# Routing the first group of tokens inside the attention stage of a two-layer graph and mixture-of-experts kernel

**Trace summary.** One profiled execution on the slowest core, in us unless ns is written; L12 is line 12 of the kernel. 1 busy time (PEld: TensorE's weight loads), 2 busy tenths in 40 slices (PEclk: granted clock), 3 DMA queues, 4 the chain that ended last, 5 costly groups with the idle time before them and its releaser, 6 DMA issues. The chain is left out here.

```text
span 278.6 us, 4712 instructions; the slowest of 8 cores (277.3 to 278.8 us)
## 1 busy us (share of the span) xinstructions
PE 237.3 (85%) x1544; PEld 159.6 (57%) x1544; DVE 197.1 (71%) x614; ACT 154.6 (55%) x267; POOL 108.9 (39%) x120
## 2 busy tenths in 40 slices
PE   2675859989999999999969869977999988793895
PEld 1442535667777676677747624443544534693695
DVE  1856876698898989998947347878578485467433
ACT  1453455646757577767677344653643725962442
POOL 2899704555545353453240160077075051021000
PEclk9998997999999999999999986999999999999599
DMA  6866454216444343680000000000000000000000
GB/s 171 251 208 223 156 171 155 76 78 228 154 151 153 151 151 151 193 263 2 2 0 0 2 1 0 0 2 0 0 4 0 1 0 2 0 1 0 2 0 19
DMA packets 6796, 21.76 MB, mean 78 GB/s; under 512 B 1491, under 2 KB 4214, under 8 KB 4470
## 3 DMA queue, kind: packets, MB, share of 16 engines
q1 hardware_dynamic: 6624, 21.28, 23.0%
q10 hardware_dynamic: 150, 0.20, 0.3%
HBM read 21.35 MB, written 0.13 MB: 77 GB/s over the span
## 5 line engine op out<-in xcount | busy, mean ns | idle before, releaser
L436 POOL TENSOR_SCALAR mask_slot<-slotA 128x1024 bf16<-128x1024 int32 x14 | 50.9, 3634 | 51.3 <-DVE mx L482 51.1
L523 ACT ACTIVATE pT<-bank 128x512 f16<-128x512 f32 x64 | 38.0, 597 | 40.0 <-PE bank L505 39.7
L545 PE MATMUL bank<-pT,v 128*128 128x256 f16 x384 | 51.4, 273 | 0.0
L518 DVE TENSOR_TENSOR pT<-bank,pT 128x512 f16<-128x512 f32 x64 | 42.6, 685 | 11.9 <-ACT pT L523 11.2
L459 PE MATMUL bank<-xT,tT 128*128 128x512 f16 x192 | 47.4, 398 | 0.7 <-DVE xT L325 0.7
L505 PE MATMUL bank<-ident,z 128*128 128x128 f32 x256 | 38.8, 276 | 10.1 <-DVE pT L518 8.1
L545 PEld LDWEIGHTS bank<-pT,v 128*128 128x128 f16 x384 | 37.6, 98 | 3.9
L505 PEld LDWEIGHTS bank<-ident,z 128*128 128x128 f32 x256 | 29.8, 141 | 16.0 <-issue 10.6
L482 DVE CUSTOM_DVE_ANT_0 z<-bank,mask_slot 128x512 f32<-128x512 f32 x56 | 35.2, 683 | 0.6
L814 PE MATMUL bank<-hid_ring,w2a 128*128 128x512 f32 x64 | 34.1, 615 | 1.2 <-DVE hid_ring L803 1.1
L494 ACT ACTIVATE z<-z,neg_max 128x2048 f32<-128x2048 f32 x16 | 31.9, 1993 | 2.6 <-DVE neg_max L486 2.6
(11 more groups left out here) (211 smaller groups left out, 360.6 us busy)
## 6 DMA issues: line engine op xcount, KB each, us to landing
slotA<-in_adj SPq DMA_DIRECT2D x16, 1024.0 KB, 6.1
x<-in_x SPq DMA_DIRECT2D x4, 256.0 KB, 5.3
w1b_raw<-in_w1b SPq DMA_DIRECT2D x1, 1024.0 KB, 10.9
w2b<-in_w2b SPq DMA_DIRECT2D x1, 1024.0 KB, 13.2
raw<-in_w1a SPq DMA_DIRECT2D x1, 512.0 KB, 7.8
w2a<-in_w2a SPq DMA_DIRECT2D x1, 512.0 KB, 7.8
raw<-in_wqkv ACTq DMA_DIRECT2D x1, 192.0 KB, 4.5
out<-x SPq DMA_DIRECT2D x1, 128.0 KB, 1.9
```

What stands on the lines that cost most here:

```text
L436: return eng.tensor_scalar(mask_of(n)[:, cols], adj_slot[:, n % ADJ_RING, cols], 0.0, MASKED, ALU.is_le, ALU.mult)
L518: eng.tensor_tensor(pT16[:, u // 2, keys, 1, rows], src, pT16[:, u // 2, keys, 0, rows], ALU.subtract).then_inc(A.s[f"spilled{q % 2}"], 1)
L523: eng.activation(pT16[:, u // 2, keys, 0, rows], src, ACT.Copy).then_inc(A.s["spilled_hi"], 1)
L545: mm = pe.matmul(bank[6 + w][:, 0:PAIR * P], v16[:, j, s, :], pT16[:, w, j, t, :], start=j == 0 and n == 0, stop=j == TILES - 1 and n == 2)
```

**Starting point.**

| what | value |
|---|---|
| time, median of 3 (lowest to highest) | 280.96 us (280.15 to 281.22) |
| time of the profiled execution | 281.16 us |
| span in the profile, slowest core (all cores) | 278.8 us (277.3 to 278.8) |
| granted TensorE clock, mean of a core | 0.962 to 0.975 |
| TensorE (PE) busy | 237.3 us, 85% |
| VectorE (DVE) busy | 197.1 us, 71% |
| ScalarE (ACT) busy | 154.6 us, 55% |
| GpSimd (POOL) busy | 108.9 us, 39% |
| GpSimd's mask, 128 x 1024, mean of 14 | 3634 ns |
| VectorE's mask, 128 x 1024, mean of 12 (50 to 140 us) | 862 ns |

**Task.**

```python
x = x + elu(softmax(where(adj > 0, q @ k.T / sqrt(d), -9e15)) @ v)   # q, k, v from layernorm(x), 2048 x 128
t = layernorm(x)                                                     # layer 0 experts, 8 of them, top 2
x = x + t + sum_e combine[:, e:e+1] * (gelu(t @ w1[e] + b1[e]) @ w2[e] + b2[e])
Wh = layernorm(x) @ W                                                # layer 1 graph attention
e = leaky_relu(Wh @ a1 + (Wh @ a2).T, 0.2)
x = x + elu(softmax(where(adj > 0, e, -9e15)) @ Wh)
u = layernorm(x)                                                     # layer 1 experts, 8 of them, top 2
x = x + sum_e combine[:, e] * (relu(u @ W1[e] + b1[e]) @ W2[e] + b2[e])
```

**Patch.**

- The norm of group 0 and its logits are made inside the attention stage: statistics in tile 8, GpSimd's part after its mask of tile 11, transpose and split in tile 11, logits in tile 13. They use banks 6 and 7 where those rest. The split tokens go to a place of their own (`xT_early`, over the raw expert weights), since the attention still reads `xT`.
- Steps 1 to 9 of the gate chain stand behind the spills of tile 14, steps 10 to 17 and the cuts behind those of tile 15. The statistics of group 1 follow there too, and GpSimd's part of them comes before the experts.
- The first two hidden products stand before the transposes of tile 15; the gate terms are turned before the last two parts of the values.
- From tile 8 on VectorE masks three eighths of the columns and GpSimd five.
- One of VectorE's tasks of layer 1, the scores of chunk 0, moves from the last group of experts to the one before.
- The last group's two copies go from ScalarE to VectorE; the last bias product comes before a transpose (`last_b_pe`, `own_turn_pe(5)`).
- Around the norm of the own rows TensorE makes 18 and then 4 products that nothing reads.

```diff
         w1a = sb("w1a", [P, 2, EXPERTS, D], f16)
         w1a_raw = raw[:, 4 * D:(4 + EXPERTS) * D].rearrange("p (e d) -> p e d", d=D)
+
+        xT_early = raw[:, 4 * D:4 * D + GW].bitcast(f16).rearrange("p (s n) -> p s n", s=2)
         w2a = sb("w2a", [P, EXPERTS, D])
...
 
 
+        def turned_x(ch, i, g):
+            return xT_early if ch is pre and i == 0 else xT[:, g, :, :]
+
+
         def norm_hi(act, ch, i, g, b, tiles=GROUP):
             held(act, (ch.turned, i + 1))
-            act.activation(xT[:, g, 0, 0:tiles * P], bank[b][:, 0:tiles * P], ACT.Copy).then_inc(ch.hi_done, 1)
+            act.activation(turned_x(ch, i, g)[:, 0, 0:tiles * P], bank[b][:, 0:tiles * P], ACT.Copy).then_inc(ch.hi_done, 1)
 
...
             held(dve, (ch.hi_done, i + 1))
             cols = slice(0, tiles * P)
-            dve.tensor_tensor(xT[:, g, 1, cols], bank[b][:, cols], xT[:, g, 0, cols], ALU.subtract)\
+            kept = turned_x(ch, i, g)
+            dve.tensor_tensor(kept[:, 1, cols], bank[b][:, cols], kept[:, 0, cols], ALU.subtract)\
                .then_inc(ch.lo_done, 1)
...
             sp.dma_start(adj_slot[:, n % ADJ_RING, :], a["adj"][bass.ts(n, P), :]).then_inc(adj_loaded(A, n), 16)
 
-        DVE_COLS, GP_COLS = slice(0, N // 2), slice(N // 2, N)
+        def dve_columns(n):
+            return N // 2 if n < EARLY_STATS else 3 * N // 8
...
             n = GROUP * g + u
             held(dve, *mask_waits(A, g, u))
-            mask_columns(dve, n, DVE_COLS).then_inc(A.s["mask_made"], 1)
+            mask_columns(dve, n, slice(0, dve_columns(n))).then_inc(A.s["mask_made"], 1)
 
...
         def mask_gp(gp, A, g, u):
             held(gp, *mask_waits(A, g, u))
-            mask_columns(gp, GROUP * g + u, GP_COLS).then_inc(A.s["mask_made_gp"], 1)
+            n = GROUP * g + u
+            mask_columns(gp, n, slice(dve_columns(n), N)).then_inc(A.s["mask_made_gp"], 1)
...
                     first_lo_dve(dve, norm_before[c])
                 held(dve, (A.s["scores_ready"], CHUNKS * n + c + 1),
-                     (A.s["mask_made_gp"], n + 1 if c >= CHUNKS // 2 else 0))
+                     (A.s["mask_made_gp"], n + 1 if (c + 1) * GW > dve_columns(n) else 0))
                 dve.tensor_tensor_reduce(z[:, w, c * GW:(c + 1) * GW], bank[c][:, :],
...
 
 
-        def gates_pe(pe, layer, i, g, b, tiles=GROUP):
-            held(pe, (pre.lo_done, i + 1))
+        def gates_pe(pe, layer, i, g, b, *bank_free, tiles=GROUP):
+            held(pe, (pre.lo_done, i + 1), *bank_free)
             gw = (g0, g1)[layer]
...
                 for n, (s, t) in enumerate(SPLIT3):
                     mm = pe.matmul(bank[b][:, u * EXPERTS:(u + 1) * EXPERTS],
-                                   xT[:, g, s, u * P:(u + 1) * P], gw[:, t, :], start=n == 0, stop=n == 2)
+                                   turned_x(pre, i, g)[:, s, u * P:(u + 1) * P], gw[:, t, :],
+                                   start=n == 0, stop=n == 2)
             mm.then_inc(logits_ready, 1)
...
         def gate_dve(dve, layer, i, g, b, k, tiles=GROUP):
             T, M = {n: t[:, 0:tiles, :] for n, t in gt.items()}, {n: t[:, 0:tiles] for n, t in gm.items()}
-            lg = bank[b][:, 0:tiles * EXPERTS].rearrange("p (u e) -> p u e", e=EXPERTS)
             orders = order[:, 0:tiles, :]
...
 
             if k == 0:
+                lg = bank[b][:, 0:tiles * EXPERTS].rearrange("p (u e) -> p u e", e=EXPERTS)
                 after(0, (logits_ready, i + 1))
...
 
         def terms_turn_pe(pe, i, b):
-            held(pe, (gate_cut, TERMS_STEPS * (i + 1)), (terms_made, 6))
+            held(pe, (gate_cut, TERMS_STEPS * (i + 1)), (terms_made, 6), (at[0].s["masked"], CHUNKS * TILES))
             for u in range(GROUP):
...
             m = EXPERTS * g + e
             b = e % HIDDEN_BANKS
-            held(pe, (pre.lo_done, i + 1), (fired, m + 1 - HIDDEN_BANKS))
+            held(pe, (pre.lo_done, i + 1), (fired, m + 1 - HIDDEN_BANKS), (at[0].s["masked"], CHUNKS * TILES),
+                 (split_lo, ROUTED))
             for n, (s, t) in enumerate(SPLIT3):
-                mm = pe.matmul(bank[b][:, :], w1a[:, s, e, :], xT[:, g, t, :], start=n == 0, stop=n == 2)
+                mm = pe.matmul(bank[b][:, :], w1a[:, s, e, :], turned_x(pre, i, g)[:, t, :], start=n == 0, stop=n == 2)
             mm.then_inc(hidden, 1)
...
 
         FIRST_BANK, PRE_BANK, POST_BANK = 3, 7, 6
+
+
+        EARLY_STATS, EARLY_TURN, EARLY_GATES, NEXT_STATS = 8, 11, 13, 15
+        EARLY_STEPS = {14: range(1, 10), 15: range(10, GATE_STEPS)}
+
+
+        def resting(n):
+            pair = n // 2 - 2
+            return 6 + pair % 2, (at[0].s["normed"], PAIR * (pair + 1))
...
                     if g == 0 and u == 0:
                         v_pe(pe, 2)
+                    if last and u == GROUP - 1:
+                        hidden_pe(pe, 0, 0, 0)
+                        hidden_pe(pe, 0, 0, 1)
                     for q in range(QUARTERS):
...
                         if there:
                             values_pe(pe, A, pair, w, QUARTERS * (u % 2) + q, PAIR * QUARTERS)
-                        if last and u == GROUP - 1 and q == 1:
-                            norm_turn(pe, pre, i, FIRST_BANK, (A.s["masked"], CHUNKS * TILES))
+                        if q == 1 and GROUP * g + u == EARLY_TURN:
+                            norm_turn(pe, pre, i, *resting(EARLY_TURN))
+                        if q == 1 and GROUP * g + u == EARLY_GATES:
+                            gates_pe(pe, 0, i, 0, *resting(EARLY_GATES))
                     if g == 0 and u == 0:
...
                         t_pe(pe, u + 1)
             pairs = TILES // PAIR
-            hidden_pe(pe, 0, 0, 0)
-            hidden_pe(pe, 0, 0, 1)
-            gates_pe(pe, 0, i, 0, FIRST_BANK)
             turn_back_pe(pe, A, pairs - 2, 0)
...
             values_pe(pe, A, pairs - 1, 1, 1, 4)
             hidden_pe(pe, 0, 0, 2)
+            terms_turn_pe(pe, i, FIRST_BANK)
             values_pe(pe, A, pairs - 1, 1, 2, 4)
             values_pe(pe, A, pairs - 1, 1, 3, 4)
             hidden_pe(pe, 0, 0, 3)
-            terms_turn_pe(pe, i, FIRST_BANK)
+            spread_pe(pe, 0, 0)
             turn_back_pe(pe, A, pairs - 1, 1)
-            spread_pe(pe, 0, 0)
...
                     if not (last and u + 2 >= GROUP):
                         mask_dve(dve, A, g + (u + 2) // GROUP, (u + 2) % GROUP)
-                    if last and u == GROUP - 1:
-                        norm_lo(dve, pre, i, 0, FIRST_BANK)
+                    n = GROUP * g + u
+                    if n == EARLY_TURN:
+                        norm_lo(dve, pre, i, 0, resting(n)[0])
+                    if n == EARLY_GATES:
+                        gate_dve(dve, 0, i, 0, resting(n)[0], 0)
                     spill(dve, "dve", A, g, u, (2, 3))
+                    for k in EARLY_STEPS.get(n, ()):
+                        gate_dve(dve, 0, i, 0, None, k)
+                    if n == max(EARLY_STEPS):
+                        gate_cut_dve(dve, 0)
+                    if n == EARLY_STATS:
+                        norm_stats(dve, pre, i, 0, (A.s["x_done"], PAIR))
+                    if n == NEXT_STATS:
+                        norm_stats(dve, pre, 1, 1, (A.s["x_done"], 2 * PAIR))
                     if g == 0 and u == 0:
...
                         dve.tensor_tensor(gbias[:, :], gbias[:, :], gbias2[:, :], ALU.add).then_inc(bias_made, 1)
                         dve.wait_ge(bias_made, 1)
-                    if last and u == 1:
-                        norm_stats(dve, pre, i, 0, (A.s["x_done"], PAIR))
-            for k in range(GATE_STEPS):
-                gate_dve(dve, 0, i, 0, FIRST_BANK, k)
-            gate_cut_dve(dve, 0)
...
                     for q in range(QUARTERS):
                         spill(act, "act", A, g, u, (q,))
-                        if last and u == GROUP - 1 and q == 2:
-                            norm_hi(act, pre, i, 0, FIRST_BANK)
+                        if q == 1 and GROUP * g + u == EARLY_TURN:
+                            act.wait_ge(split_lo, ROUTED)
+                            norm_hi(act, pre, i, 0, resting(EARLY_TURN)[0])
                     if not (last and u == GROUP - 1):
...
             for e in range(3):
                 fire_act(act, 0, e)
+            rows_act(act, i, FIRST_BANK)
             out_act(act, A, pairs - 1, 1)
             fire_act(act, 0, 3)
-            rows_act(act, i, FIRST_BANK)
...
         POST_AT = {"stats": 1, "turn": 4, "hi": 4, "lo": 4, "a": 5, "b": 6, "wh": 7}
         POST_AT_LAST = {"stats": 1, "turn": 4, "hi": 4, "lo": 4, "b": 5, "wh": 6}
-        SCORES_AT_LAST = {2: 0, 3: 1, 6: 2}
+        SCORES_AT = {(2, 1): 0, (LAST, 2): 1, (LAST, 6): 2}
...
                     out_dve(dve, g - 1)
                 if g < LAST:
-                    if e == PRE_AT["stats"]:
+                    if e == PRE_AT["stats"] and g > 0:
```

(44 more changed lines are left out.)

**Predicted.** The prediction took TensorE to bound the middle of the attention stage (busy 38.42 of 40 us). Gains of 3.9 + 2.4 + 0.8 + 2.3 + 0.2 = 9.6 us, less perhaps 0.5, gave 271.8 us, range 269.0 to 275.5.

**Outcome.** The kernel now needs 2.9% more time.

The changed kernel takes 289.39 us (median of 4, 289.05 to 289.62) against 281.09 us before: a ratio of 1.0292, 95% interval 1.0252 to 1.0332. It is 8.3 us slower; the forecast was 271.8 us. The times and ratios of the experiments leave out five slower executions, of 289.6 to 293.6 us, in which the cores of one die had a granted clock of 0.89 (two of five with halves, two of four with the columns in two instructions, one of four with the unread products).

What follows compares the result with a forecast made beforehand.

Steps and rivals of the forecast that it cites:

- The step that failed: Attention stage: GpSimd's mask grows from 3.63 to about 4.5 us inside a pitch of some 7.3 us, costing nothing.
- strongest way to be wrong: Eight tiles: wider mask and added steps cost 0.9 us each; half-clock unread products delay norm 2 us; 282.5 us; slower 0.03.
- The last tile's gap and clock: Before the last tile's transposes: hidden products fill TensorE's 2.01 us idle, clock holds, spread comes 3.9 us earlier.
- the norm's copy in tile 11: Attention stage, tile 11: the norm's copy between the spills costs perhaps 0.5 us.
- Group 1's statistics ahead of the experts: Start of experts: TensorE's 1.92 us wait for GpSimd goes; fifth Gelu comes 2.4 us earlier beyond the first gain.
- 0.8 us of clock: After TensorE's wait for group 1's centred tiles: the cold clock should go too, saving 0.8 us.
- The end of the kernel: Eighteen unread products fill 3.1 of TensorE's 4.01 us idle; with the clock up, about 2.3 us of expert work is saved.
- the earlier last bias product: End of the kernel: moving the last bias product earlier gives 0.2 us.

**Why the prediction was wrong.**

**The main cause.** From tile 8 on the change has GpSimd mask 1280 columns in one instruction instead of 1024. While that instruction works, VectorE's own mask and its two additions after the exponentials, all of them from SBUF to SBUF, do not proceed until near its end: the mask of 768 columns took 2162 ns in the mean where it takes 540 alone, one of the additions 2025 ns for 415. VectorE became the bound of the attention stage (39.76 us busy of the 40 from 80 to 120 us), and from GpSimd's mask of tile 8 to that of tile 15 it took 67.66 us for 51.75. With the halves put back and everything else of the change kept, the kernel took 275.0 us, and 289.4 us with the wide mask; the wide mask alone, added to the kernel before, took that from 281.05 to 294.64 us. Both show some 14 us. It is the single wide instruction that costs them: with the same 1280 columns in two instructions, of 1024 and 256, the changed kernel took 275.0 us too.

**The step that failed.** The prediction said that GpSimd's mask, grown from 3.63 to about 4.5 us, fits in the 7.3 us from one tile to the next, "so it should cost nothing". The length was right (4.53 us) and so was the slack: no masked maximum waited for GpSimd's columns. But this weighs an engine by its own queue alone. The profile before had the hint: VectorE's mask of 1024 columns took 862 ns in the mean from 50 to 140 us, and 670 at its shortest. Some of them took 1.43 us, and those were the ones that started 2.7 us after GpSimd's mask and so ran into its end. Here one shape with two durations was an instruction that waits for something that no semaphore shows. The prediction named the wider mask as its strongest way to be wrong, with VectorE and so TensorE waiting 0.9 us in each of eight tiles, the unread products useless, and 282.5 us in the end; by its own terms that is 283.3 us (271.8, and 7.2 for the tiles, 2.3 for the lost gain and 2 for the late norm). The direction was this one, the size was not: each tile grew by 2.3 us (15.9 by seven), while the unread products did their work.

**What a rule of the skill says of it.** The Trainium skill, "SBUF — State Buffer", section "Who interferes with whom", states that a VectorE instruction with two inputs in SBUF contends with a GpSimd instruction that reads SBUF, and one in a mode that uses two ports with any of GpSimd, for a shared pair of ports, and that this pair is an exclusive lock which the first holds for its whole instruction. The trace agrees on which instructions are held: the additions with two inputs in SBUF and the mask (that it runs in such a mode no run shows), and not those that read PSUM. For the whole instruction it does not agree here: beside a GpSimd mask of 1024 columns the additions, two inputs in SBUF, took their 0.42 us when they started 1.1 to 2.3 us after it, and VectorE's mask its 0.67 us when it started 1.2 to 2.2 us after it. By the rule both would have waited until GpSimd's 3.63 us were over; here the measurement decides.

**The last tile's gap and clock: right in kind, its number by luck.** The prediction put 3.9 us on filling TensorE's idle time before the last tile's transposes, less 0.5 for the norm's copy in tile 11. With the halves put back and all else of the change kept, TensorE idles 0.72 us there for 2.01, and the clock stays at 1.00 on all eight cores; before, it was below 1.00 there on six of them, while cores 0 and 4 kept 1.00 after the same 2.01 us. Counted from GpSimd's mask of tile 8, the first spread product comes at 85.6 us (159.13 less 73.52) for 89.1 before (161.69 less 72.56): 3.5 us earlier, for 3.4 forecast. Two errors cancel in this. From GpSimd's mask of tile 15 on the product comes 5.4 us earlier (31.96 us for 37.38), more than the 3.9 of the forecast; and the seven tiles before it grew by 1.9 us (53.65 for 51.75), more than the 0.5. Of those 1.9, 1.3 lie between the masks of tiles 11 and 13 (16.20 us for 14.90). There VectorE's two additions at 104.88 and 106.43 us are held to 1.51 and 1.14 us, 1.8 more than alone, while GpSimd, in this kernel, centres group 0, adds it to `x` (L768) and begins its next mask; the mask behind them, held by 0.76 us before, runs free. The other 0.6 lie before the mask of tile 15 (7.28 us for 6.67), where VectorE makes the low part of the norm's split (0.69 us):

```profile
103.02 1.74 POOL L210 TENSOR_SCALAR pre_xn<-x,pre_neg,pre_rstd 128x128 f32<-128x128 f32 x4
104.84 1.28 POOL L768 TENSOR_TENSOR x<-x,pre_xn 128x512 f32<-128x512 f32 x1
106.20 3.70 POOL L444 TENSOR_SCALAR mask_slot<-slotA 128x1024 bf16<-128x1024 int32 x1
```

That these waits carry the growth is read from the trace and was not tested apart.

**Group 1's statistics ahead of the experts: half of it.** For taking them early the prediction expected 2.4 us more by the fifth Gelu, and 0.8 us of clock. With the halves put back the fifth Gelu comes 5.1 us earlier on the same count (92.7 for 97.8 us after the mask of tile 8), so this term gave 1.6 us. The norm's transpose still idles 1.07 us, now for ScalarE's late exponentials. The clock is 1.00 there, as expected (0.86 from 162 to 172 us before, on the slowest core; six of the eight cores kept 1.00 there before too), but no 0.8 us show: when group 1's gate terms are turned the lead is still 5.1 us. Then some of it is lost. At the turn of group 2's terms the lead is 5.0 us (122.0 for 127.1), at that of group 3's 3.4 (142.6 for 146.0), and at the last spread product of group 3 4.3 (159.3 for 163.6). The loss falls where the change has put VectorE's scores of chunk 0, a task to which the prediction gave no term: the second of its two instructions, which starts at 203.56 us beside an addition of GpSimd (203.17 to 204.75 us), takes 1.75 us for the usual 0.68, and TensorE then waits 1.30 us for VectorE, where it did not wait before:

```profile
205.96 1.13 PE L825 MATMUL bank<-hid_ring,w2a 128*128 128x512 f32 x2 [1.30 <-DVE hid_ring L814]
```

With GpSimd's 1280 columns in two instructions the same task holds GpSimd instead: its four centring steps take 2.75 us for 1.74, TensorE waits 1.87 us for them, and the lead falls from 5.2 to 2.4 us between the same two turns. Without the moved task no kernel of this kind was run, so its price stays a reading of traces.

**The end of the kernel: right.** 2.3 us were forecast for the unread products that fill TensorE's 4.01 us of idle time, and added alone to the kernel before they took it from 281.05 to 278.7 us. From the last spread product to the end it takes 40.3 us with the halves put back (273.1 less 232.83) and took 42.6 before (278.8 less 236.19), which is the products' share; the earlier last bias product and the copies on VectorE, forecast at 0.2 us, show nothing beside it.

So against the forecast sum of 9.1 us (9.6 less 0.5) the change without the wide mask gave 6.0 us (281.05 to 275.0): right in sign and two thirds in size. The wider mask, booked at zero, cost 14.

**What to carry to other kernels.**

Before work goes to GpSimd, look at which VectorE instructions that use SBUF alone will run beside it, and compare their shortest with their mean duration in the profile (here 670 and 862 ns): a spread can be an instruction that is held, though the rows call it busy. Then try the size of GpSimd's instruction, not only its share; here 1024 and 256 columns cost nothing where 1280 in one cost 14 us. And slack in an engine's own queue is no proof that its work is free.

**What the runs showed of the hardware.**

- While a 128 x 1024 GpSimd mask (3.63 us) runs, VectorE's mask is free when it starts 1.2 to 2.2 us after it, and so are additions that start 1.1 to 2.3 us after it; a mask that starts 2.7 us after takes 1.43 us for 0.67. Right at the start it is not free: an addition that starts 0.2 us after took 1.14 us for 0.42.
- With 128 x 1280 (4.53 us) no such free stretch was seen: additions that start 1.15 us after end 4.1 us after, masks that start 1.2 us after end 4.9 us after it; only the additions that start 4.2 us after, at its very end, take their 0.42 us. Where between 1024 and 1280 columns the behaviour turns, and why, was not tried.
- TensorE idle for 2.01 us was followed by a mean granted clock of 0.66 over 5 us (of the two levels, 1.2 GHz for part of them). That is the slowest core; on cores 0 and 4 of the same execution the same 2.01 us was followed by 1.00, so the length of the idle time does not settle it alone. With 1.46 us of products ahead of a remaining 0.72 us the clock stayed at 2.4 GHz. At the end 4.01 us idle was followed by the low level (0.50 from 258 to 263 us), and 3.09 us of products with 1.09 us left idle was not.
